# Four-head attention: another rule for where the products for the row maxima stand among TensorE's other work

## The diff under test

Each step's count of products for maxima is now set by the step's length in units given in `lengths` (a `room`, smaller in steps in which the job before ends) and no longer the same for all steps. Within the step the products are placed at the points whose modelled time comes closest to an even spacing, with a penalty for a point already used, and no product stands ahead of the first score. After the second score a product of head 0 or 1 is preferred, at other points one of head 2 or 3, out of the four of the same block that are in hand. Each row sum is followed by its own point. Because the order among the four heads can change, the waits for a job's last or first product now name four.

```diff
--- before.py
+++ after.py
@@ -1002,14 +1002,10 @@
             count = len(chunks)
             each = self.left_until_rows(n + 1) + self.done_in(n) if n + 1 < len(self.jobs) else 0
             for i, c in enumerate(chunks):
-                at = each * (i + 1) * (count + 1) // count ** 2 if n == 0 else each * (i + 2) // count
-                if job.mode == "causal":
-                    sizes = [S - self.first_query(n, j) for j in chunks]
-                    at = math.ceil(each * (sum(sizes[:i + 1]) / sum(sizes) + 0.3))
-                now = at - self.done_in(n)
-                spread, given = [[], [], [], [], []], list(self.give(now))
-                for place, step in zip(sorted((1, 2, 3, 4, 0)[j % 5] for j in range(len(given))), given):
-                    spread[place].append(step)
+                room = [self.room(n, j) for j in chunks]
+                part, ahead = sum(room[:i + 1]) / sum(room), 0.3 if job.mode == "causal" else 1 / count
+                at = round(each * (part * (1 + ahead) if n == 0 else part + ahead))
+                spread = self.spread(n, c, list(self.give(at - self.done_in(n))))
                 s = self.number(n, c)
                 for h in (0, 1):
                     if s > 1 and self.is_summed(s - 2):
@@ -1030,16 +1026,16 @@
                         yield "diagonal", late
                     if late[0] != n:
                         yield "settle", late[0]
-                    for den in self.dens_of(s):
+                    for j, den in enumerate(self.dens_of(s)):
                         yield "den", den
+                        yield from spread[4 + j]
                         if den == self.dens(den[0])[-1]:
                             yield "settle_den", den[0]
                             turns = self.turns(den[0])
                     if late[0] != n and not self.own_den:
                         turns = self.turns(late[0])
-                    yield from spread[4]
                 else:
-                    yield from spread[3] + spread[4]
+                    yield from spread[3]
                 late = n, c
         yield "value", late
         if job.mode == "upper":
@@ -1051,6 +1047,33 @@
             yield "settle_den", n
         yield from self.turns(n)
 
+    def lengths(self, n, c):
+
+        full = (S - self.first_query(n, c)) / S
+        return [1.4 * full, (1.4 if self.jobs[n].mode == "upper" else 1.0) * full] + [1.0 for _ in self.dens_of(self.number(n, c))]
+
+    def room(self, n, c):
+
+        s = self.number(n, c)
+        ended = [d for d in (s - 1, s - 2) if n and d >= 0 and (
+            any(den == self.dens(n - 1)[-1] for den in self.dens_of(d)) if self.own_den else d == self.number(n, self.chunks(n)[0]))]
+        return sum(self.lengths(n, c)) - (0.8 * len(ended) if self.jobs[n].mode != "causal" else 0)
+
+    def spread(self, n, c, given):
+
+
+        lengths = self.lengths(n, c)
+        times = [0.0, 0.35 * lengths[0]] + [sum(lengths[:j + 1]) for j in range(len(lengths))]
+        spread, banks = [[] for _ in times], [step for step in given if step[0] == "max"]
+        for j, step in enumerate(given):
+            place = min(range(1, len(times)), key=lambda p: abs(times[p] - (j + 0.6) * times[-1] / len(given)) + 0.5 * len(spread[p]))
+            if step[0] == "max":
+                liked = [b for b in banks if b[1][:3] == banks[0][1][:3] and (b[1][3] < 2) == (place == 2)] or banks
+                step = liked[0]
+                banks.remove(step)
+            spread[place].append(step)
+        return spread
+
     def turns(self, n):
         return [("turn_den", n), ("invert", n), ("divide", n)]
 
@@ -1106,7 +1129,8 @@
     def wait_maxima(self, w):
 
         last = len(self.jobs) - 1
-        w.wait_ge(*self.maxed.at(*self.items(last)[-1]))
+        for item in self.items(last)[-4:]:
+            w.wait_ge(*self.maxed.at(*item))
 
     def pair_of(self, *name):
         return self.k.plan.bank[(self.tag,) + name] if self.k.plan.counted else 0
@@ -1159,7 +1183,8 @@
 
     def pool_max_parts(self, e, w, n):
         nm, nt, np_, pool, parts = self.nm[n % 3], self.nt[n % 3], self.np[n % 3], self.k.pool, self.max_parts
-        w.wait_ge(*(self.max_taken.at(n, "all") if self.in_parts(n) else self.max_taken.at(*self.items(n)[-1])))
+        for point in [self.max_taken.at(n, "all")] if self.in_parts(n) else [self.max_taken.at(*item) for item in self.items(n)[-4:]]:
+            w.wait_ge(*point)
         if n > 2:
             w.wait_ge(*self.max_turned.at(n - 3))
         w.wait_ge(*pool.now())
@@ -1334,7 +1359,7 @@
             if step == "max":
                 n, q, part, h = i
                 w.wait_ge(*self.maxed.at(*i))
-                if n > 2 and i == self.items(n)[0]:
+                if n > 2 and i in self.items(n)[0:4]:
                     w.wait_ge(*self.max_parts.at(n - 3, 2))
                 view = ps[:, self.pair_of("max", *i), :]
                 if self.jobs[n].mode == "causal":
```

## The computation

```python
# layer 0: T = 512, D = 16; the self attention, and the cross attention to 1024 rows
att = jnp.where(causal, jnp.einsum('bhqd,bhkd->bhqk', q, k) * scale, -jnp.inf)
y = jnp.einsum('bhqk,bhkd->bhqd', softmax(att), v)
y = y + jnp.einsum('bhqk,bhkd->bhqd', softmax(jnp.einsum('bhqd,bhkd->bhqk', qc, kc) * scale), vc)
# layer 1: D = 32; called with y = x (causal=True) and with the context (causal=False)
a = softmax(jnp.einsum('bhsd,bhtd->bhst', q, k) * D ** (-0.5))
if causal:
    a = a * (jnp.arange(t)[None, :] > jnp.arange(s)[:, None])
o = jnp.einsum('bhst,bhtd->bhsd', a, v)
```

## Baseline

| | |
|---|---|
| time before, median of 3 | 1762.0 us (1750.03 to 1797.08) |
| the profiled execution: its own time, its span | 1751.77 us, 1750.0 us |
| granted TensorE clock, mean of the span | 0.939 |
| PE busy | 1579.6 us (90%) |
| PE weight loads busy | 837.0 us (48%) |
| VectorE (DVE) busy | 858.6 us (49%) |
| ScalarE (ACT) busy | 690.7 us (39%) |
| GpSimd (POOL) busy | 570.8 us (33%) |
| TensorE idle before L1225, released by the reduction a_nm of L1345 | 18.4 us in 37 waits |

### Profiler output for the unedited kernel

One profiled execution on the slowest core, in us unless ns is written; L12 is line 12 of the kernel. 1 busy time (PEld: TensorE's weight loads), 2 busy tenths in 40 slices (PEclk: granted clock), 3 DMA queues, 4 the chain that ended last, 5 costly groups with the idle time before them and its releaser, 6 DMA issues.

```text
span 1750.0 us, 24214 instructions
## 1 busy us (share of the span) xinstructions
PE 1579.6 (90%) x9690; PEld 837.0 (48%) x9703; DVE 858.6 (49%) x1829; ACT 690.7 (39%) x1010; POOL 570.8 (33%) x688
## 2 busy tenths in 40 slices
PE   8999989999999988896676999899899999995997
PEld 5788843333323363574353343356233333463565
DVE  2265558588835554101575277315777774212221
ACT  3433223566653432221513455532255556421111
POOL 3033142500114423001301165641267777603000
PEclk9999989999998989898787999999799999996999
DMA  5000020000000028451004000041100000182100
GB/s 191 1 1 1 1 51 1 1 1 1 1 1 1 1 86 288 149 201 37 25 1 55 0 1 1 25 132 54 61 1 1 1 1 25 50 330 83 40 11 8
DMA packets 70340, 84.24 MB, mean 48 GB/s; under 512 B 24945, under 2 KB 55890, under 8 KB 69203
## 3 DMA queue, kind: packets, MB, share of 16 engines
q1 hardware_dynamic: 67395, 75.31, 13.5%
q0 software_dynamic: 2832, 7.38, 1.3%
HBM read 63.56 MB, written 19.51 MB: 47 GB/s over the span
## 4 chain that ended last, share of the span: by engine, by line
PE 47%; DVE 6%; ACT 3%; DMA 2%; issue 2%; POOL 2%; SPq 0%; DVEq 0%; ACTq 0%; POOLq 0%
PE psum L1253 7%; PE psum L3098 4%; PE psum L1225 4%; PE psum L1272 4%; PE psum L2434 3%; PE psum L2441 3%; PE psum L1294 3%; PE psum L2040 3%; PE psum L1399 2%; PE psum L3119 2%; DVE a_nm L1345 2%; PE psum L2032 2%; PE psum L2424 2%; PE psum L1249 1%; PE psum L2449 1%
## 5 line engine op out<-in xcount | busy, mean ns | idle before, releaser
L1345 DVE TENSOR_REDUCE a_nm<-psum 128x1 f32<-128x512 f32 x384 | 250.0, 685 | 137.3 <-PE psum L1225 122.7
L1345 DVE TENSOR_REDUCE xa_nm<-psum 128x1 f32<-128x512 f32 x256 | 160.7, 681 | 37.7 <-PE psum L1225 20.8
L1307 ACT ACTIVATE a_w<-psum 128x1024 f32<-128x1024 f32 x112 | 110.4, 1022 | 94.4 <-PE psum L1253 71.8
L1307 ACT ACTIVATE xnT<-psum 128x1024 f32<-128x1024 f32 (+3 forms) x104 | 95.6, 952 | 86.6 <-PE psum L1253 63.0
L1253 PE MATMUL psum<-a2qT,a2kT 32*128 32x512 f32 x512 | 111.0, 602 | 0.0
L1253 PE MATMUL psum<-xa_cq,xa_ckT 32*128 32x512 f32 x512 | 105.0, 587 | 0.0
L1225 PE MATMUL psum<-a2kr,a2qr 32*128 32x512 bf16 x256 | 89.7, 405 | 9.8 <-DVE a_nm L1345 8.8
L1151 POOL TENSOR_TENSOR a_w<-a_w 128x512 f32<-128x512 f32 x60 | 76.2, 1270 | 20.4 <-PE psum L1272 14.2
L3098 PE MATMUL psum<-sw_wv,sw_xgT 128*128 x176 | 80.1, 609 | 0.5 <-ACT sw_xgT L3142 0.4
L1225 PEld LDWEIGHTS psum<-a2kr,a2qr 32*128 32x128 bf16 x256 | 21.5, 92 | 121.0 <-DVE a_nm L1345 110.1
L1249 PE MATMUL psum<-a_mrow,onesb 3*128 3x512 bf16 x384 | 78.0, 388 | 1.4 <-DVE a_mrow L1358 0.5
(11 more groups left out here) (528 smaller groups left out, 3240.7 us busy)
## 6 DMA issues: line engine op xcount, KB each, us to landing
mo_w<-in_L_ffn_W SPq DMA_DIRECT2D x16, 1024.0 KB, 7.6
sw_wv<-in_L_ffn_w_v SPq DMA_DIRECT2D x4, 2048.0 KB, 17.8
scratch_a2v<-co_v SPq DMA_DIRECT2D x16, 256.0 KB, 2.4
scratch_a2k<-co_k SPq DMA_DIRECT2D x16, 256.0 KB, 3.3
a2kT<-scratch_a2k SPq DMA_DIRECT2D x8, 512.0 KB, 8.2
a2v<-scratch_a2v SPq DMA_DIRECT2D x4, 1024.0 KB, 11.4
sw_wp<-in_L_ffn_w_proj SPq DMA_DIRECT2D x4, 1024.0 KB, 19.7
a1li<-in_L_xattn_a_li_w SPq DMA_DIRECT2D x2, 1024.0 KB, 5.3
```

What stands on the lines that cost most here:

```text
L1307: e.activation(self.weights(n, c)[:, 2 * jj:2 * jj + 2, lo:S], ps[:, pr:pr + 2, lo:S], ACT.Exp, scale=self.scale).then_inc(*self.weighed.m ...
L1345: e.tensor_reduce(self.nm[n % 3][:, q, part, h:h + 1], view, AX.X, ALU.max, negate=True).then_inc(*self.max_taken.mark(*i))
```

## On the chip

The kernel now needs 1.5% less time.

The changed kernel takes 1727.64 us (median of 4 runs, 1725.92 to 1729.82). The ratio to the kernel before is 0.985, with a 95% interval of 0.980 to 0.9899: faster, and by less than 2%. The ratio compares fast runs, so of the kernel before it takes 1750.03, 1750.34 and 1762.0 us and leaves out the slow one of 1797.08. The profiled execution took 1727.11 us, its span is 1725.4 us.

The account below looks back on a forecast made before the run. TensorE was taken to set the pace in the four attentions, VectorE second. Savings of 22 (second cross), 9 (first cross), 7 (upper) and 0 (causal) made 38 us off 1762: 1724 us, range 1690 to 1758.

Parts of the forecast that it names:

- three cases: Whole kernel against the one before: faster by over 2% (chance 0.5), within 2% (0.44), slower (0.06).
- 9 for the first: First cross attention: 9 us saved, a smaller term because it is closer to VectorE's limit (79% busy).
- A product on occupied rows splits the score pair: Four attentions: a product for maxima on the first score group's rows delays the second group, costing 1.19 us a step.
- The pair of 2.42 us: Second cross attention before: score groups from 1302.88 to 1305.30 us, read as split by a product on occupied rows.
- the packed one: Score groups with no product between them on their own rows: all four heads side by side, eight records in 1.23 us.
- Half the steps are split, 1.19 us each, of which 22 us stay: Second cross attention, 64 steps: 32 split steps x 1.19 = 38 us, of which 22 us are kept as gain.
- VectorE's floor of 2.74 us: Second cross attention: four reductions of 685 ns per step need 2.74 us in any case, limiting the gain to 22 us.
- The causal attention has no choice of heads, so 0: Causal self attention: no choice of heads there, so 0 us gained.
- 7 us in the upper attention: Strictly-upper self attention, 32 steps in 153 us: 7 us saved.
- The strongest way to the other side: With scores packed, VectorE's two banks limit; in-order products stall scores and values; gain paid back, about 1765 us.

## Looking back

### Why the prediction came near, and where it was wrong

**The main cause.** The change gains in three places and gives part back.

The two cross attentions gain 19.7 us. In the second, a steady job fell from 31.38 to 29.39 us, mainly because the products for maxima are better spaced: before, in three of the eight score pairs of a job, the product between the two scores waited 0.50 to 0.97 us for VectorE to reduce its bank, and the second score waited behind it; in a steady job after the change no product between two scores waits for VectorE. In the first, a steady job fell from 24.2 to 23.16 us, and its pairs got no shorter (12.6 us a job before, 12.8 after). There VectorE was busy 109.0 of 121.2 us in five jobs before and 109.8 of 115.8 after, and its idle time ahead of the reductions fell from 37.7 to 27.8 us, about what this attention gained; that this is the cause is read from the traces, and no run shows it by itself.

The causal attention gains 9.2 us, and 8.9 of them have one cause: the step that splits the maxima into parts moved behind the second score, and GpSimd's 2.61 us of casts with it, so that the cut at the diagonal no longer waits behind them. Moving this one step in the kernel before took the long job from 21.2 to 12.3 us.

The stretches up to and through the strictly-upper attention, and up to the second cross attention, lose 8.2 us; with the old rule kept in the upper attention, and the new one in the others, 6.4 us of this came back there, and the kernel took 1724.1 us, against 1727.6, though the runs of the two overlap. The remaining 3.9 us, at the start, can't be put down to the rule: the kernel with only that one step moved, whose order there is that of before, came to its first finished cross job after 333.8 us instead of 338.4.

**The time.** 1724 us was forecast from 38 us off; about 25 came (24.6 by the two spans); of the three cases the one given most, faster by over 2% at 0.5, did not come, since the ratio is 0.985. That 1724 came near 1727.64 is luck, as two errors cancel: the base was too high and the gain too large. The prediction started from 1762, the median of three runs between 1750.03 and 1797.08; a later series of 20 runs of the kernel before has a median of 1751.45, and 38 us off that would have been 1713. And the terms missed in both directions: 22 us for the second cross attention (measured 10.2), 9 for the first (9.5 with its last two jobs, the one term of the right size, though not by shorter pairs), 7 for the upper one (a loss instead) and 0 for the causal one (9.2).

**"A product on occupied rows splits the score pair": wrong as a mechanism.** The prediction took it that a product for maxima between the two scores of a step, on rows that the first score occupies, makes the second score start only after the first, and that the choice of heads cures it. The pair of 2.42 us that it read this way was split by a bank. In the kernel before:

```profile
1302.70 0.71 DVE L1362 STREAM_TRANSPOSE a_turned_den<-a_raw 128x512 f32<-128x512 f32 x1
...
1303.34 1.85 DVE L1345 TENSOR_REDUCE a_nm<-psum 128x1 f32<-128x512 f32 x3
...
1304.04 0.09 PEld L1225 LDWEIGHTS psum<-a2kr,a2qr 32*128 32x128 bf16 x1 [0.97 <-DVE a_nm L1345]
```

VectorE first transposed sums of an earlier job, so the reduction that frees the bank began late, the product's weights waited for it 0.97 us, and the second score stood behind the product in TensorE's list. The next two pairs are split as well (2.37 and 2.40 us), and there the product between the scores is one of head 3, on free rows; its weights wait for VectorE too:

```profile
1308.92 0.09 PEld L1225 LDWEIGHTS psum<-a2kr,a2qr 32*128 32x128 bf16 x1 [0.50 <-DVE a_nm L1345]
...
1312.48 0.09 PEld L1225 LDWEIGHTS psum<-a2kr,a2qr 32*128 32x128 bf16 x1 [0.53 <-DVE a_nm L1345]
```

The pair that the prediction took as the packed one, at 1324.05 us, on the other hand has a product of head 0, on occupied rows, between its scores in the list, and so has this one, in which the product starts 0.87 us after the first score:

```profile
1300.03 1.23 PE L1253 MATMUL psum<-a2qT,a2kT 32*128 32x512 f32 x8
...
1300.90 0.46 PE L1225 MATMUL psum<-a2kr,a2qr 32*128 32x512 bf16 x2
```

The two kernels that take the change apart say the same. The eight pairs of a steady job of the second cross attention took 14.3 us before and 11.8 after. With the new places and counts and the old order of heads they took 11.2, with the choice of heads alone 15.1: places and counts pack the pairs, and the choice of heads does not. Occupied rows by themselves delay the product and not the second score, as here in the first cross attention of the kernel before, where the pair takes 1.53 us:

```profile
365.25 0.80 PE L1253 MATMUL psum<-xa_cq,xa_ckT 32*128 32x512 f32 x2
...
365.53 0.39 PE L1249 MATMUL psum<-xa_mrow,onesb 3*128 3x512 bf16 x2
...
366.11 0.37 PE L1225 MATMUL psum<-xa_ckr,xa_cqr 32*128 32x512 bf16 x1
```

The list has first score, product for head 0, second score. The second score (365.53) starts ahead of the product (366.11), which waits until the first score leaves head 0's rows; so, other than said of the kernel before, TensorE does not start everything in the order of its list. What occupied rows cost is this delay, about a microsecond, by which the reduction and the bank come late; with a head on free rows the product starts 0.02 us after the score. So the choice of heads does count, but not by packing: alone it saved 0.61 us a job in the second cross attention, while places and counts without it saved 1.36. That it does so through the earlier reductions is read from these starts; no run shows it by itself.

The Trainium skill, page "TensorE: Matmul & The Clock Gate", section "The mechanism" of the part on packing small matmuls, says that products start and end strictly in program order. The trace differs here in the starts, 365.53 ahead of 366.11 for a product that stands earlier in the list, and the measurement decides; that products on different row groups overlap, as the Trainium skill also says there, the trace bears out.

**"Half the steps are split, 1.19 us each, of which 22 us stay": oversized, 10.2 measured.** In a steady job of the kernel before, three of the eight pairs took about 2.4 us, two about 1.8, and three 1.05 to 1.23; after the change none took over 1.94. The pairs of a job became 2.5 us shorter and the job 2.0. Packing the pair does not give back the whole 1.19 us, since other engines then hold the scores. In the changed kernel:

```profile
1318.25 0.09 PEld L1274 LDWEIGHTS psum<-a_mrow,onesb 3*128 3x128 bf16 x2 [0.48 <-ACT a_w L1332]
```

Here the second score waits 0.48 us for ScalarE, which takes the two exponentials of the step before one after the other (1.94 us), and the visible waits of TensorE's products for VectorE in layer 1 grew from 18.4 us to 26.6. Five jobs took 9.8 us less, though TensorE's busy time fell by 14.3. VectorE's floor of 2.74 us for four reductions of 685 ns, by which the prediction cut the term, was not the limit: three of them follow each other within 1.85 us, and a step of the changed kernel's job lasts 3.67 us on average.

**"The causal attention has no choice of heads, so 0": wrong.** This term was put at nothing, and 9.2 us came. The gain came from neither heads nor counts; other steady causal jobs even went from 12.2 to 12.85 us. The prediction looked at TensorE's and VectorE's use of the list and not at GpSimd's, which follows the same one. A wait of 2.49 us behind GpSimd stood in the trace of before, and with it 17 us at the granted clock of 0.50.

**"7 us in the upper attention": the wrong sign.** Its jobs took 16.97 instead of 16.54 us. With the choice of heads alone they took 15.97, with the change but the old, even counts 16.38: so the heads gave 0.57 us a job, the new places took back 0.41, and the dealing by length 0.59.

**The strongest way to the other side,** new waits on VectorE's banks that pay the gain back, showed in part: the waits grew, by 8.2 us in layer 1, and the gain was not paid back.

### What to carry to other kernels

An order that several engines follow is to be checked for each of them: a step moved for TensorE's sake also moves what GpSimd does behind it, and that was worth 9 us, about as much as all the finer placing in the second cross attention. Before a delay on TensorE is put down to occupied rows, look at what released the product's weight load; if it is the reader of its bank, the cure is an earlier start or another place of the products, and the next wait is likely to come from another engine. A rule with good places for one loop need not suit another: here the counts by length helped the first cross attention, did nothing in the second and hurt the upper one.

### What the runs showed of the hardware

TensorE waited 2.49 us, from 546.8 to 549.3 us of the span. At 548.7 us, still in the wait, its clock fell to the lower of its two levels (granted 0.50, that is 1.2 of 2.4 GHz), where it stayed for 17 us, and the job took 8.9 us longer: the clock cost more than twice the wait itself. Two kernels with this wait (2.49 us in the kernel before, 2.50 with the choice of heads alone) show the same job of 21.2 us; with the wait gone the job has granted clock 1.00. The Trainium skill, page "TensorE: Matmul & The Clock Gate", section "HAM oscillation — how this bites in real kernels", tells of a kernel whose waits for transfers send TensorE's clock back to the low rate again and again; the trace agrees that a wait does this, here a single one, for GpSimd.

Reductions of 128x512 show 685 ns each but follow one another every 0.6 us (three within 1.85 us). And a product can start after one that stands behind it in the list, if that one uses other rows (365.53 and 366.11 us, in the kernel before).

Low clock outside the steady jobs varies too: on the way from the upper to the first finished job of the second cross attention it lasted 31 us with the new rule in layer 0 alone, and 44 us with the rule in the second cross attention as well, though the order differs there in the last job only, which is under way when the longest stretch of low clock ends. No run here says why.
